# A two-layer graph network: second-layer table rows stored as three bf16 parts, and three bf16 products per step in place of one in fp32

### What does this kernel compute?

```python
h = relu(layernorm(x))
h = (h @ W).reshape(n, 4, 64)
scores = einsum(leaky_relu(h[src]), a_src) + einsum(leaky_relu(h[dst]), a_dst)   # one per edge and head
w = softmax(scores, axis=0)                       # over all edges
out = segment_sum(h[src] * w[:, :, None], dst)    # one row per node
return x + out.reshape(n, 256) + b
```

### What does the change do?

Each table row of 260 fp32 numbers is stored as three rows of 260 bf16 numbers: the number rounded to bf16 (high), the rest rounded to bf16 (mid), and what is then left (low). The row grows from 1040 to 1560 bytes. The stage that makes the rows has, for each group, two copies on ScalarE and two subtractions on VectorE more, and its loops are unrolled. The gathers bring the three parts at once; the selections are bf16, and TensorE adds the products of the selection with the three parts into the same PSUM buffer. The wider ring takes the place of first-layer buffers, which now end with the first layer's stage.

```diff
--- before.py
+++ after.py
@@ -142,7 +142,7 @@
         y_d = dram("y_d", (P, 2, NP))
         yo_d = dram("yo_d", (NP, D))
         x1_d = dram("x1_d", (NP, D))
-        row1_d = dram("row1_d", (NP, ROW))
+        row1_d = dram("row1_d", (NP, 3 * ROW), BF16)
 
 
         acc = sb("acc", [P, NT + 1, ROW])
@@ -719,13 +719,13 @@
                             pool.indirect_dma_start(hs_d, bass.IndirectOffsetOnAxis(rstage[:, u, t:t + 1], 0),
                                                     hrow[:, u, t, :], None).then_inc(scattered[u], 16)
 
-        ring = sb("ring", [P, 4, KT, ROWG])
-        idx_stage = sb("idx_stage", [P, 4, KT], U32)
-        sel32 = sb("sel32", [P, 2, KT, P])
         rawmax = sb("rawmax", [P, KT, H])
 
         scan_ctx = ctx.enter_context(ExitStack())
 
+        ring = sb("ring", [P, 4, KT, ROWG], F32, scan_ctx)
+        idx_stage = sb("idx_stage", [P, 4, KT], U32, scan_ctx)
+        sel32 = sb("sel32", [P, 2, KT, P], F32, scan_ctx)
         bc3 = sb("bc3", [3 * 2 * S, NP], BF16, scan_ctx)
         esel = sb("esel", [3 * 2 * S, 2 * S, P], BF16, scan_ctx)
         a_neg = sb("a_neg", [P, 2, S], F32, scan_ctx)
@@ -1947,8 +1947,11 @@
             mrow = sb("mrow", [1, 2 * H], F32, c)
             mall = sb("mall", [P, 2 * H], F32, c)
             dif = sb("dif", [P, 2, NT, H], F32, c)
+            split = sb("split", [P, 2, G, 3, ROW], BF16, c)
             psQ = ps("psQ", [P, 4, 512], F32, c)
-            m = {n: sem(n) for n in "mx_r mxT col_r colT row_r all_d dl_q dif_r exp_r row_ready row_out".split()}
+            m = {n: sem(n) for n in ("mx_r mxT col_r colT row_r all_d dl_q dif_r exp_r weighted high_ready rest_ready mid_ready "
+                                     "row_ready").split()}
+            row_out = [sem(f"row_out{p}") for p in range(2)]
             nc.all_engine_barrier()
             with nc.Block() as block:
                 @block.vector
@@ -1966,16 +1969,37 @@
                     dve.tensor_tensor(dif[:, 1, :, :], sd1[:, :, :], mall[:, H:2 * H].unsqueeze(1).to_broadcast([P, NT, H]),
                                       ALU.subtract).then_inc(m["dif_r"], 1)
                     dve.wait_ge(m["exp_r"], ONE + 2)
-                    with dve.Fori(0, NG) as g:
-                        a4 = acc[:, dyn(g * G, G), 0:D].rearrange("p t (h f) -> p t h f", h=H)
-                        dve.tensor_tensor(a4, a4, acc[:, dyn(g * G, G), D:ROW].unsqueeze(3).to_broadcast([P, G, H, F]),
-                                          ALU.mult).then_inc(m["row_ready"], 1)
+                    rows = lambda g: acc[:, g * G:(g + 1) * G, :]
+
+                    def weigh_rows(g):
+                        a4 = rows(g)[:, :, 0:D].rearrange("p t (h f) -> p t h f", h=H)
+                        dve.tensor_tensor(a4, a4, rows(g)[:, :, D:ROW].unsqueeze(3).to_broadcast([P, G, H, F]),
+                                          ALU.mult).then_inc(m["weighted"], 1)
+
+                    weigh_rows(0)
+                    for g in range(NG):
+                        if g + 1 < NG:
+                            weigh_rows(g + 1)
+                        dve.wait_ge(m["high_ready"], ONE + g + 1)
+                        dve.tensor_tensor(rows(g), rows(g), split[:, g % 2, :, 0, :], ALU.subtract).then_inc(m["rest_ready"], 1)
+                        dve.wait_ge(m["mid_ready"], ONE + g + 1)
+                        dve.tensor_tensor(split[:, g % 2, :, 2, :], rows(g), split[:, g % 2, :, 1, :], ALU.subtract
+                                          ).then_inc(m["row_ready"], 1)
 
                 @block.scalar
                 def _(act):
                     act.wait_ge(m["dif_r"], ONE + 1)
                     act.activation(acc[:, 0:NT, D:ROW], dif[:, 0, :, :], ACT.Exp).then_inc(m["exp_r"], 1)
                     act.activation(fnode[:, :, :], dif[:, 1, :, :], ACT.Exp).then_inc(m["exp_r"], 1)
+                    for g in range(NG + 1):
+                        if g < NG:
+                            act.wait_ge(m["weighted"], ONE + g + 1)
+                            if g >= 2:
+                                act.wait_ge(row_out[g % 2], ONE + 16 * (g // 2))
+                            act.copy(split[:, g % 2, :, 0, :], acc[:, g * G:(g + 1) * G, :]).then_inc(m["high_ready"], 1)
+                        if g >= 1:
+                            act.wait_ge(m["rest_ready"], ONE + g)
+                            act.copy(split[:, (g - 1) % 2, :, 1, :], acc[:, (g - 1) * G:g * G, :]).then_inc(m["mid_ready"], 1)
 
                 @block.tensor
                 def _(pe):
@@ -1988,21 +2012,21 @@
 
                 @block.sync
                 def _(sp):
-                    with sp.Fori(0, NG) as g:
+                    for g in range(NG):
                         sp.wait_ge(m["row_ready"], ONE + g + 1)
-                        sp.dma_start(grp(row1_d)[dyn(g, 1)].rearrange("o p t f -> (o p) t f"), acc[:, dyn(g * G, G), :]
-                                     ).then_inc(m["row_out"], 16)
-                    sp.wait_ge(m["row_out"], ONE + 16 * NG)
+                        sp.dma_start(grp(row1_d)[g], split[:, g % 2, :, :, :].rearrange("p t q r -> p t (q r)")).then_inc(row_out[g % 2], 16)
+                    sp.wait_ge(row_out[0], ONE + 16 * (NG // 2 + 1))
+                    sp.wait_ge(row_out[1], ONE + 16 * (NG // 2))
 
 
         with ExitStack() as c:
             scope[0] = c
-            ring1 = sb("ring1", [P, SLOTS1, ROW], F32, c)
+            ring1 = sb("ring1", [P, SLOTS1, 3 * ROW], BF16, c)
+            sel1 = sb("sel1", [P, 8, P], BF16, c)
             idx1 = sb("idx1", [P, 2, 8], U32, c)
             psAcc = ps("psAcc", [P, 4, 512], F32, c)
             m = {n: sem(n) for n in "cleared idx_ready1 slots_free arrived1 sel_ready1 step_seen main1_done evac1_done".split()}
             gathered1 = [sem(f"gathered1_{u}", start=0) for u in range(8)]
-            sel1 = sel32[:, :, :, :].rearrange("p s t n -> p (s t) n")
             nc.all_engine_barrier()
             with nc.Block() as block:
                 @block.gpsimd
@@ -2051,7 +2075,7 @@
                     dve.wait_ge(m["cleared"], ONE + 1)
 
                     def select(k, u):
-                        dve.tensor_scalar(sel1[:, u, :], iota[:, :], dst_tbl1[:, dyn(k, 1)], None, ALU.is_equal
+                        dve.tensor_scalar(sel1[:, u, :], iota_b[:, :], dst_tbl1[:, dyn(k, 1)], None, ALU.is_equal
                                           ).then_inc(m["sel_ready1"], 1)
 
                     def evacuate(k, u):
@@ -2078,8 +2102,11 @@
                         if not isinstance(k, int) or k >= 4:
                             pe.wait_ge(m["evac1_done"], ONE + k - 3)
                         pe.wait_ge(m["arrived1"], chunk + ONE + 1)
-                        pe.matmul(psAcc[:, u % 4, 0:ROW], sel1[:, u, :], ring1[:, dyn(chunk % SLOTS1, 1), :].rearrange("p a r -> p (a r)"),
-                                  start=True, stop=True).then_inc(m["main1_done"], 1)
+                        for q in range(3):
+                            ins = pe.matmul(psAcc[:, u % 4, 0:ROW], sel1[:, u, :],
+                                            ring1[:, dyn(chunk % SLOTS1, 1), q * ROW:(q + 1) * ROW].rearrange("p a r -> p (a r)"),
+                                            start=(q == 0), stop=(q == 2))
+                        ins.then_inc(m["main1_done"], 1)
 
                     for u in range(8):
                         step(u, u)
```

### What did one profiled run look like?

How to read it: one execution, slowest core, us unless ns; L and a number is a source line. 1 busy time by engine, 2 the same in 40 slices (tenths; PEclk the granted TensorE clock), 3 DMA queues, 4 the chain that set the end, 5 groups by cost and what they waited for, 6 DMA issues and landing times. The chain is left out here.

```text
span 6349.3 us, 122277 instructions
## 1 busy us (share of the span) xinstructions
PE 4810.6 (76%) x20491; PEld 2651.0 (42%) x20492; DVE 4189.7 (66%) x10122; ACT 2530.6 (40%) x5950; POOL 3444.5 (54%) x3555
## 2 busy tenths in 40 slices
PE   4640375888787888888885566579989999999996
PEld 3540133444444444444444555423333333333332
DVE  4879376888888888888884677655554555555555
ACT  3039455777777777777772455400000000000000
POOL 0001103777777777777771111067777777777771
PEclk8555687999999999999997788755565555555555
DMA  4011233444444444444434111043333333333333
GB/s 126 19 52 34 83 107 125 120 121 119 121 120 121 118 110 118 120 120 120 119 108 134 45 46 46 23 130 106 104 105 104 105 104 103 105 104 104 104 103 97
DMA packets 293203, 631.09 MB, mean 99 GB/s; under 512 B 66049, under 2 KB 176910, under 8 KB 293022
## 3 DMA queue, kind: packets, MB, share of 16 engines
q0 software_dynamic: 170304, 476.07, 27.6%
q1 hardware_dynamic: 122847, 154.44, 7.4%
HBM read 552.86 MB, written 77.40 MB: 99 GB/s over the span
## 5 line engine op out<-in xcount | busy, mean ns | idle before, releaser
L1036 POOL DMA_INDIRECT ring<-row_d,idx_stage x1812 | 1763.6, 973 | 892.6 <-issue 499.7
L2081 PE MATMUL psAcc<-ring,sel 128*128 x3328 | 2007.5, 709 | 159.5 <-issue 52.4
L2019 POOL DMA_INDIRECT ring<-row_d,idx x1616 | 1531.3, 948 | 691.0 <-issue 377.0
L2062 DVE TENSOR_TENSOR acc<-acc,psAcc 128x260 f32 x1664 | 707.2, 425 | 1055.0 <-PE psAcc L2081 1048.0
L2081 PEld LDWEIGHTS psAcc<-ring,sel 128*128 128x128 f32 x3328 | 821.9, 307 | 1344.4 <-issue 1344.4
L1146 PE MATMUL psAcc<-wrow,sel 128*128 128x260 f32 x3616 | 1002.1, 400 | 1.0 <-DVE wrow L1133 1.0
L2038 ACT COPY idx<-src_tbl 128x8 uint32 (+1 forms) x202 | 39.7, 197 | 2029.9 <-SPq L2033 1964.6
L1146 PEld LDWEIGHTS psAcc<-wrow,sel 128*128 128x128 f32 x3616 | 627.3, 190 | 234.6 <-DVE wrow L1133 145.1
L1354 PE MATMUL psY<-hc,ident 128*128 128x448 f32 x896 | 458.7, 594 | 225.2 <-DVE hc L1299 225.0
L1133 DVE TENSOR_TENSOR wrow<-ring,psW 128x780 f32<-128x780 f32 (+2 forms) x900 | 618.5, 687 | 1.0 <-ACT psW L1126 1.0
L1046 ACT ACTIVATE square<-iota_b,dst_tbl 128x128 bf16<-128x128 bf16 x1820 | 580.6, 392 | 0.0
(11 more groups left out here) (334 smaller groups left out, 5947.3 us busy)
## 6 DMA issues: line engine op xcount, KB each, us to landing
ring<-row_d,idx_stage POOLq DMA_INDIRECT x1812
ring<-row_d,idx POOLq DMA_INDIRECT x1616, 2.8
xg<-in_x SPq DMA_DIRECT2D x14, 896.0 KB, 5.8
row_d<-rg SPq DMA_DIRECT2D x7, 924.0 KB, 4.8
row_d<-acc SPq DMA_DIRECT2D x7, 910.0 KB, 6.8
h_d<-hg SPq DMA_DIRECT2D x7, 896.0 KB, 8.7
keys<-key_d SPq DMA_DIRECT2D x1, 6272.0 KB, 18.3
xs<-hs_d SPq DMA_DIRECT2D x14, 448.0 KB, 5.1
```

Of the source, the lines that this page charges most:

```text
L1036: pool.indirect_dma_start(ring[:, u, t, :], None, row0_d, bass.IndirectOffsetOnAxis(idx_stage[:, u, t:t + 1], 0)).then_inc(gathered[u], 16)
L2019: pool.indirect_dma_start(ring1[:, u, :], None, row1_d, bass.IndirectOffsetOnAxis(idx1[:, u // 8 % 2, u % 8:u % 8 + 1], 0)).then_inc(gathe ...
L2062: dve.tensor_tensor(to, to, psAcc[:, u % 4, 0:ROW], ALU.add).then_inc(m["evac1_done"], 1)
L2081: pe.matmul(psAcc[:, u % 4, 0:ROW], sel1[:, u, :], ring1[:, dyn(chunk % SLOTS1, 1), :].rearrange("p a r -> p (a r)"), start=True, stop=Tru ...
```

### How long did it take before?

| | us |
|---|---|
| median of 3 runs | 6345.96 (6345.0 to 6348.89) |
| profiled execution, its own time | 6351.06 |
| its span in the profile | 6349.3 |
| TensorE busy | 4810.6 (76%) |
| VectorE busy | 4189.7 (66%) |
| GpSimd busy | 3444.5 (54%) |
| ScalarE busy | 2530.6 (40%) |

### What happened to the run time?

New time over old: 1.078, so slower.

| | before | after |
|---|---|---|
| median, us | 6347.07 (6345.0 to 6348.89) | 6840.07 (6832.43 to 6843.37) |
| span of the profiled execution, us | 6349.3 | 6841.6 |

The ratio is 1.078 (95% interval 1.076 to 1.079): the changed kernel is slower by 7.8%.

What follows compares the result with a forecast made beforehand. It took TensorE as full and the gathers, at 1.25 us each, as the next limit: 6346 - 112 (41 from pace, the rest from a tail falling from 79 to about 8) + 50 of preparation = 6284 us, between 6258 and 6335.

Steps and rivals of the forecast that it cites:

- three bf16 products would take 1.17 us: Second layer, TensorE: three bf16 products replacing the fp32 one take 1.17 us, under the gathers' 1.25.
- as forecast (0.39): Second layer, TensorE: one bf16 product, 0.096 us for 128 columns, scaled to 260 columns and half the clock.
- the sum: Whole kernel: 6346 us, less 112 gained in the second layer, plus 50 of preparation, gives 6284.
- TensorE's 478 of 500 busy us: Second layer before the change: TensorE read as full, at granted clock 0.50, with a step of 1.28 us.
- The rival named: Second layer: wider rows or VectorE's bf16 selections lengthen gathers from 1.25 to 1.30, 81 us, giving 6365; slower 0.12.
- the gathers' pace of 1.25 us as the limit behind TensorE: Second layer: gathers keep 1.25 us despite wider rows; 1615 of them take 2019 us, 41 less.
- The preparation: Weighting seven groups before the gathers: from 13.6 us to some 60, plus 4 for the store; 50 added.
- A group was to take 8.5 us: Preparation: three VectorE passes of 2 us, with one ScalarE copy between two of them, per group.
- not 2.2: Preparation: each ScalarE copy of 1820 elements takes about 2.2 us, by the 0.63 us for 512.
- the 60 forecast: Preparation: seven groups at about 8.5 us each take some 60 us, against 13.6 before.
- 4 more were forecast: End of the preparation: the larger last store adds 4 us.

### Why was the prediction wrong?

It said 6284 us, 1% faster; the kernel took 6840, 7.8% slower.

- **The main cause.** TensorE's instruction queue, not its array, sets the step. With one product addressed by a register a step of the loop needs 1.23 us of queue (loading the chunk's number, registers, waits, the product), whatever the product itself takes: 0.40 us in bf16 at a granted clock of 0.50, or 0.70 in fp32 at 1.00 in the few steps of the kernel before ahead of the clock's fall. Each further product whose address comes from a register adds 0.13 us. Three of them make 1.50, and the branch of the loop 0.4 more in each eighth step: with it 1.54 on the mean in place of 1.28, and 0.26 times 1664 steps make up the 434 us by which the stage is longer in the trace. That it is the addresses is shown by two kernels that differ in them (and so in the slots that two of the three products read): with a loop of 64 steps and three register addresses 6738 us, 1.49 a step; with one register address and two fixed ones 6310, 1.24 a step. The quarter of a microsecond, times 1664 steps, is 416 of the 427 us between them. In the first steps, unrolled ahead of the loop, the same two kernels need 1.30 and 1.03 us a step.
- **The step that failed: three bf16 products would take 1.17 us, "under 1.25, so the gathers become the limit".** The array's time is not where it went wrong: one bf16 product alone took 0.40 us, as forecast (0.39), and three, whose records overlap, 0.83. But the array's time was taken for TensorE's step; the 1.22 us that the queue needs in each step, and the price of an address taken from a register, have no term in the sum. The prediction read TensorE's 478 of 500 busy us in the kernel before as a full array. It was not full: at the same granted clock of 0.50 the stage's first products started 0.90 to 0.94 us apart. In the loop the queue's 1.22 us set the step, and the records of a product, which last 1.23, covered the gaps. The trace of before showed this there, and in the three steps in which a product of 0.70 us came after 0.5 to 0.6 us of idle time.
- **The rival named, gathers that the wider rows lengthen to 1.30 us, was the wrong one.** The direction came out as it had it, the reason not: the ring's first 64 gathers of wide rows started 1.25 us apart, and with half of the gathers left out the time stayed at 6847.
- **What was right: the gathers' pace of 1.25 us as the limit behind TensorE.** With the products' slots in the ring fixed at build time 400 gathers passed in 500 us, and the kernel took 6296 us (6285 without the load of the chunk's number too). Both kernels sum wrong rows; they show the 6284 of the prediction, reached once the queue was out of the way.
- **The preparation: 50 us more forecast, 53 measured, but not in the way forecast.** A group was to take 8.5 us, bound by the copies and passes; in the middle it takes 10.8. ScalarE's timeline, kernel after, and VectorE's last pass:

```profile
4144.10 1.71 ACT L1999 CAST split<-acc 128x1820 bf16<-128x1820 f32 x1 [7.81 <-DMA row_d<-split]
4145.71 1.70 ACT L2002 CAST split<-acc 128x1820 bf16<-128x1820 f32 x1
...
4154.90 1.71 ACT L1999 CAST split<-acc 128x1820 bf16<-128x1820 f32 x1 [7.48 <-DMA row_d<-split]
...
4196.93 2.06 DVE L1986 TENSOR_TENSOR split<-acc,split 128x1820 bf16<-128x1820 f32 x1 [1.77 <-ACT split L2002]
```

The high copy of a group waits 7.5 us until the store of two groups earlier has freed the buffer, and the mid copy of the group ahead stands behind it on ScalarE's queue; only then can that group be finished and stored. So each turn holds a whole store, two buffers or not. The copies were cheaper than estimated, 1.71 us and not 2.2, but the groups take 70 us to the end of the last pass, in place of the 60 forecast and of 13.6 before. The first gather follows that pass after 9.2 us, 3.4 less than before, where 4 more were forecast. That the sum came out at 53 is luck in part.

What stays open: how the 1.23 us divides among the load, the computing of registers and the waits. A part of it is the loop's own: unrolled, with the step's number fixed at build time, the same step with one product needs 0.98 us and that with three 1.30, 0.2 to 0.25 less than in the loop; which of the loop's register instructions that is, no run here separates. In the loop with all slots fixed at build time, other limits (gathers, VectorE) hid TensorE's own step. Fixed slots with the right rows in them were not tried.

### What carries over to other kernels?

An engine that its records show as busy all the time need not be limited by its array: records of neighbouring products overlap, and they can cover the gaps that its instruction queue leaves. Before products are split into more and smaller ones, look for a stretch of the same loop where the product is short (a higher clock), and take the time from start to start there, not the busy time; if it does not shrink with the product, the queue sets it, and each instruction added to the queue can have a price, one that computes a product's address in a register above all. A releaser named for a gap is then to be checked against what the program waits for.

### What did the runs show of the hardware?

- A product addressed from a register cost TensorE's queue 0.13 us more, in the loop (1.49 us a step with three, 1.24 with one) and unrolled (1.30 and 1.03); two more products at fixed addresses cost 0.05 us or less (1.24 us with them and 1.23 without in the loop, 1.03 and 0.98 unrolled).
- An fp32 product of 260 columns whose records last 1.23 us at a granted clock of 0.50 did not keep the array for so long: at that clock such products started 0.90 to 0.94 us apart.
- The queue's step did not follow the array's clock: 1.22 us in the steps of the kernel before at a granted clock of 1.00, whose product took 0.70 us, and 1.23 with one bf16 product at a granted clock of 0.50. The Trainium skill's page "TensorE: Matmul & The Clock Gate", section "Wait — 56ns, not 53.3ns?", states that the sequencer runs at 1.200 GHz whatever the array does; these two numbers agree with it.
- The gathers' pace of 1.25 us did not depend on the rows' width: 1040 and 1560 bytes alike, 160 GB/s with the latter.
